# Feed-forward weights loaded as float into the weight ring, and three stages of an eight-core mixture kernel put in other places

## The chip, the cores and the metric

The kernel runs on the 8 cores of one Trainium2 chip. Each core works alone on half of one of four sequences, 2048 tokens of its own; nothing is exchanged between cores. The time is the device time of the slowest core, in microseconds (us), median of several runs.

## The reference

```python
xn = layernorm(x)                                   # x: [4, 4096, 1024] float32
a  = linear_attention(xn, Wq, Wk, Wv, Wo, ...)      # elu+1 features, 16 heads of 64
x1 = layer_norm(xn + a, g1, beta1)
y  = relu(x1 @ W1 + b1) @ W2 + b2                   # dense feed-forward, 1024 -> 4096 -> 1024
A  = layer_norm(x1 + y, g2, beta2)
h  = mod(int(xn[:, 0] + xn[:, 1]), 8)               # each token goes to experts h and h+1
F  = sum over the token's two experts e of 0.5 * (relu(xn @ W1e + b1e) @ W2e + b2e)
out = x + A + F
```

Each of the 8 experts has the same sizes as the dense feed-forward: two matrices of 1024 x 4096, 32 MB as float32, 16 MB as bf16.

## The kernel before

A core first normalizes x and computes K, V and Q in 32 groups of 128 tokens (phase A, until 420 us). Then come attention and, mixed with it, the first expert stage (until 636 us). After that a list, `STAGES`, sets what TensorE does: 22 stages, the first being the one inside attention. Each stage is one feed-forward over some blocks of 128 tokens.

- `(FEED, 0, f)` is the dense feed-forward over 4 of the core's own 16 blocks, f = 0 to 3. Its output is added to x1, normalized, and added to `out`.
- `(A, par, i)`, `(B, par, i)` and `(C, par, i)` are expert slots of 4, 2 and 1 blocks, for experts of parity par. Which expert a slot serves is worked out on the chip. Its token rows are gathered from `xnd`, and its output is scattered into `out` with an add. In the text the slots are called A01, B03, C00 and so on, and the feed stages FEED0 to FEED3.

Every stage has 32 chunks (line 1084: the first matrix, 8 matmuls each) and 64 pieces (line 1106: the second matrix, one matmul per block). It takes its weights from `ring`, 16 units of 128 x 4096 bf16 that fill 128 KB of each partition. There is one ring and no second copy: unit u of the next stage is loaded into its place once this stage has used its unit u (`unit_used`). The loads of stage k+1 are thus issued while stage k runs, the last at its end. GpSimd issues them (`gpsimd_unit`), all through one software queue:

- for an expert slot, an indirect DMA from float32 weights that converts to bf16 on the way (line 501). If a slot has the same expert as the slot just before it in `STAGES`, every row's index is out of bounds and nothing is moved; behind a feed stage the load is always made.
- for a feed stage, a plain DMA from `f1b` and `f2b` (line 498). These are bf16 copies of the dense weights in DRAM, made in phase A by 16 DMAs (line 612, one each after the key sums of groups 3 to 18).
- no load at all for a feed stage that directly follows a feed stage (`loads_weights`).

Into the same queue GpSimd puts the adding stores of outputs: `gpsimd_scatter` for slots (line 581), `gpsimd_add_rows` for a feed stage (line 595). The four row stores of a feed stage are issued during the next stage, between the unit loads of the one after it, at unit numbers that `unit_at` gives. The outputs stand in buffers `ye`. Up to the last feed stage four of them are used in turn, and VectorE may not write an output block (`vector_out`, line 1759) until the buffer's last store has landed (`ye_st`). VectorE's writing is also what empties the PSUM banks that the first chunks of the next stage need.

SyncE loads x, stores `xnd`, copies x into `out`, zeroes spare rows (lines 738 and 740), and for feed stages loads x1 rows into `ye`.

Of the kernel before, what the change touches and what calls it, by code (L numbers as in the profile page):

```python
# [40 lines left out]
FIRST_BLK = (0, 8, 16)  # L41


STAGES = ((A, 0, 1), (FEED, 0, 0), (C, 0, 0), (FEED, 0, 1), (B, 0, 3), (FEED, 0, 2), (B, 1, 3),
          (FEED, 0, 3),
          (B, 0, 0), (B, 0, 1), (C, 0, 1), (C, 0, 2), (B, 0, 2), (A, 0, 0),
          (A, 1, 1),
          (B, 1, 0), (B, 1, 1), (C, 1, 1), (C, 1, 2), (B, 1, 2), (A, 1, 0), (C, 1, 0))
NST = len(STAGES)
NSLOT = 18  # L50
# [2 lines left out]
def is_feed(k):  # L53
    return STAGES[k][0] == FEED

# [27 lines left out]
def loads_weights(k):  # L83
    return k < NST and not (is_feed(k) and is_feed(k - 1))
# [50 lines left out]

def b2_at(s):
    return 1 if 1 <= s <= FEED_SLOTS else (0 if s == 0 else (s - FEED_SLOTS + 1) % 2)


FEED_SLOTS = slot_of(FEED_END + 1)  # L140
# [65 lines left out]
class Mem:  # L206
# [13 lines left out]
    def dram(self):  # L220
        nc = self.nc
        dt = lambda n, s: nc.dram_tensor(n, s, F32, kind="ExternalInput").ap()
        self.xs = dt("xs", [L, D])
        self.wk = dt("wk", [D, D])
        self.wv = dt("wv", [D, D])
        self.wq = dt("wq", [D, D])
        self.wo = dt("wo", [D, D])
        self.f1u = dt("f1u", [HALF_UNITS * 128, 4096])
        self.f2u = dt("f2u", [HALF_UNITS * 128, 4096])
        self.ew1u = dt("ew1u", [NEXP * HALF_UNITS * 128, 4096])  # L230
        self.ew2u = dt("ew2u", [NEXP * HALF_UNITS * 128, 4096])
        self.b1_pp = dt("b1_pp", [128, FFC])
        self.eb1_pp = dt("eb1_pp", [NEXP * 128, FFC])
        self.eb2 = dt("eb2", [NEXP, D])
        self.bq_pp = dt("bq_pp", [128, KC])
        self.bv_pp = dt("bv_pp", [128, KC])
        self.bk_row = dt("bk_row", [1, D])
        self.bo_c = dt("bo_c", [128, 8])
        self.bf_rows = dt("bf_rows", [128, D])
        self.rows1 = dt("rows1", [128, 2 * D])  # L240
        self.beta2_rows = dt("beta2_rows", [128, D])
        self.g2_rows = dt("g2_rows", [128, D])
        self.ident_c = dt("ident_c", [128, 128])
        self.tri_c = dt("tri_c", [128, 128])
        self.ones_c = dt("ones_c", [128, 128])
        self.e2_c = dt("e2_c", [16, NPAIR * 128])
        self.cv_c = dt("cv_c", [128, CV_N])
        self.out = nc.dram_tensor("out", [ROWS, D], F32, kind="ExternalOutput").ap()
        self.xnd = nc.dram_tensor("xnd", [ROWS, D], BF16, kind="Internal").ap()
        self.sp3 = nc.dram_tensor("sp3", [3, D], BF16, kind="Internal").ap()  # L250
        self.f1b = nc.dram_tensor("f1b", [HALF_UNITS * 128, 4096], BF16, kind="Internal").ap()
        self.f2b = nc.dram_tensor("f2b", [HALF_UNITS * 128, 4096], BF16, kind="Internal").ap()
        self.cd = nc.dram_tensor("cd", [TOWN, D], BF16, kind="Internal").ap()
        self.x1d = nc.dram_tensor("x1d", [TOWN, D], F32, kind="Internal").ap()

# [108 lines left out]
    def sems(self):  # L364
        al = self.nc.alloc_semaphore
        self.dve_own = al("dve_own")
        self.act_own = al("act_own")

        self.sp_c = al("sp_c")
        self.beta2_in = al("beta2_in")  # L370
        self.ones_in = al("ones_in")
        self.id_in = al("id_in")
        self.wk_in = [al("wk_in0"), al("wk_in1")]
        self.wv_in = al("wv_in")
        self.wq_in = al("wq_in")
        self.wo_in = al("wo_in")
        self.fb_st = al("fb_st")
        self.zt_rdy = al("zt_rdy")
        self.spare_in = al("spare_in")

        self.x_in = [al(f"x_in{i}") for i in range(6)]
        self.st_v = al("st_v")
        self.st_r0 = al("st_r0")
        self.xn_rdy = al("xn_rdy")
        self.xn_st = [al(f"xn_st{i}") for i in range(4)]
        self.x_out = al("x_out")
        self.bb_in = al("bb_in")
        self.bb_rdy = al("bb_rdy")
        self.sp3_st = al("sp3_st")
        self.bo3_in = al("bo3_in")  # L390
        self.bf_in = al("bf_in")
        self.xn_tr = al("xn_tr")
        self.xT_rdy = al("xT_rdy")

        self.k_mm = al("k_mm")
        self.v_mm = al("v_mm")
        self.k_max = al("k_max")
        self.k_exp = al("k_exp")
        self.k_rdy = al("k_rdy")
        self.v_cp = al("v_cp")  # L400
        self.kv_mm = al("kv_mm")
        self.ks_acc = al("ks_acc")
        self.q_mm = al("q_mm")
        self.q_exp = al("q_exp")
        self.q_elu = al("q_elu")

        self.oh_rdy = al("oh_rdy")
        self.rk_mm = al("rk_mm")
        self.rk_cp = al("rk_cp")
        self.tb_rdy = al("tb_rdy")  # L410
        self.tb_mm = al("tb_mm")
# [12 lines left out]
        self.at_mm = al("at_mm")
        self.row1_in = al("row1_in")
        self.xr_in = [al(f"xr_in{i}") for i in range(3)]
        self.xr_n = al("xr_n")
        self.l1_add = al("l1_add")
        self.l1_v = al("l1_v")
        self.l1_r0 = al("l1_r0")  # L430
        self.l1_out = al("l1_out")
        self.l1_bf = al("l1_bf")
        self.c_st = [al(f"c_st{i}") for i in range(2)]
        self.x1_st = [al(f"x1_st{i}") for i in range(4)]

        self.w_in = [al(f"w_in{i}") for i in range(UNITS)]
        self.xsl_in = al("xsl_in")
        self.c_in = al("c_in")
        self.xsl_tr = al("xsl_tr")
        self.xsl_T = al("xsl_T")  # L440
        self.b1_in = [al(f"b1_in{i}") for i in range(4)]
        self.b2_in = [al("b2_in0"), al("b2_in1")]
        self.eh_mm = al("eh_mm")
        self.eh_rl = al("eh_rl")
        self.ey_mm = al("ey_mm")
        self.ey_cp = al("ey_cp")
        self.ye_st = [al(f"ye_st{i}") for i in range(5)]

        self.g2_in = al("g2_in")
        self.r_in = [al(f"r_in{i}") for i in range(4)]  # L450
        self.r_add = al("r_add")
        self.l2_v = al("l2_v")
        self.l2_r0 = al("l2_r0")
        self.o_rdy = al("o_rdy")
# [24 lines left out]
def gpsimd_unit(m, g, k, u):  # L479
# [12 lines left out]
    sem = m.w_in[place(k, u)]  # L492
    h = u % HALF_UNITS
    if is_feed(k):
        src = m.f1b if u < HALF_UNITS else m.f2b
        if u == 0:
            g.wait_ge(m.fb_st, 16 * UNITS)
        g.dma_start(out=dst, in_=src[h * 128:(h + 1) * 128, :]).then_inc(sem, 16)
    else:
        c = slot_of(k) * HALF_UNITS + h  # L500
        g.indirect_dma_start(  # L501
            out=dst, out_offset=None, in_=m.ew1u if u < HALF_UNITS else m.ew2u,
            in_offset=bass.IndirectOffsetOnAxis(ap=m.idx[:, c:c + 1].bitcast(U32), axis=0),
            bounds_check=m.last_row, oob_is_err=False).then_inc(sem, 16)
# [100 lines left out]
        g.tensor_add(m.ksum[:], m.ksum[:], m.ktm[i % 2][:]).then_inc(m.ks_acc, 1)  # L605


def gpsimd_feed_weights(m, g, u):

    h = u % HALF_UNITS  # L610
    src, dst = (m.f1u, m.f1b) if u < HALF_UNITS else (m.f2u, m.f2b)
    g.dma_start(out=dst[h * 128:(h + 1) * 128, :],
                in_=src[h * 128:(h + 1) * 128, :]).then_inc(m.fb_st, 16)


ROWS_AT = 26
UNITS_AT = 24

# [1 line left out]
def gpsimd_program(m, g):  # L620
# [10 lines left out]
    for i in range(NG):  # L631
        gpsimd_ksum(m, g, i)
        if i == 0:
            for k in range(KC):
                g.dma_start(out=m.wq_sb[:, k * D:(k + 1) * D],
                            in_=m.wq[k * 128:(k + 1) * 128, :]).then_inc(m.wq_in, 16)
        if 3 <= i < 3 + UNITS:
            gpsimd_feed_weights(m, g, i - 3)
        if i == 6:
            g.dma_start(out=m.e2_sb[:], in_=m.e2_c).then_inc(m.wo_in, 16)  # L640
            g.dma_start(out=m.tri[:], in_=m.tri_c).then_inc(m.wo_in, 16)
# [31 lines left out]
            gpsimd_scatter(m, g, 0)  # L673
        gpsimd_unit(m, g, 1, u)
    gpsimd_b1(m, g, stage_of(3))
    gpsimd_rows(m, g, 2)
    for k in range(1, NST):
        if not is_feed(k - 1) and k > 1:
            gpsimd_scatter(m, g, k - 1)
# [11 lines left out]
def gpsimd_stage(m, g, k):  # L691
# [3 lines left out]
    for u in range(UNITS):  # L695
# [4 lines left out]
        if is_feed(k - 1):  # L700
            for blk in range(4):
                if u == unit_at(k, 9 + 5 * blk):
                    gpsimd_add_rows(m, g, k - 1, blk)
        if is_feed(k) and u == 13:

            g.wait_ge(m.r_add, STAGES[k][2] + 1)
            gpsimd_b2_in(m, g, k + 1)
# [69 lines left out]
def sync_program(m, y):  # L777
# [55 lines left out]
    for k in range(1, FEED_END + 1):  # L833
        if is_feed(k):
            if k > 1:
                sync_feed_rows(m, y, k)
                y.wait_ge(m.ey_cp, 2 * k)
            y.dma_start(out=m.bf[:], in_=m.bf_rows).then_inc(m.bf_in, 16)
            sync_feed_x1(m, y, k)
            if k == 1:  # L840
                y.wait_ge(m.ey_cp, 2)
# [922 lines left out]
def vector_feed_out(m, v, k, half, ys):  # L1764
    f = STAGES[k][2]
    sl = slice(half * 512, (half + 1) * 512)
    if half == 0:
        v.wait_ge(m.bf_in, 16 * (f + 1))
        for blk in range(4):
            j = ye_at(k, blk)  # L1770
            v.wait_ge(m.r_in[j], 16 * (f + 1))
# [341 lines left out]
```

## Time and profile before

| | us |
|---|---|
| median of 3 runs | 2207.68 |
| fastest of the 3 runs | 2203.72 |
| the profiled execution, whole | 2204.76 |
| its slowest core (core 1), first to last instruction | 2203.0 |
| fastest core (core 6) | 2134.4 |
| FEED0 begins on core 1 (first chunk after attention) | 636 |
| B01 begins on core 1 | 1372 |

Core 1 is shown throughout. All stage times are read from its record, from the first chunk of one stage to the first chunk of the next.

### The profile page before, as it was taken

How to read it: one execution, taken by the hardware profiler on the slowest of the kernel's cores; microseconds unless marked ns; L12 is line 12 of the kernel's file. 1: busy time of each engine (PE TensorE's matmuls, PEld its weight loads, DVE VectorE, ACT ScalarE, POOL GpSimd, SP SyncE). 2: the span in 40 equal slices, each digit the busy share in tenths (PEclk: the TensorE clock that was granted, in tenths of full speed). 3: DMA queues.
4: the chain of work that ended last, by engine and by line, in shares of the span. 5: the costliest groups of instructions: out<-in, count | busy, mean ns of one | idle time of the engine just before them, and what ended most of it. 6: DMA issues, size and time to landing. Idle time of an engine off the chain costs nothing.

```text
span 2203.0 us, 31521 instructions; the slowest of 8 cores (2134.4 to 2203.0 us)
## 1 busy us (share of the span) xinstructions
PE 1994.1 (91%) x11800; PEld 1053.7 (48%) x11800; DVE 581.5 (26%) x1145; ACT 561.9 (26%) x1075; POOL 575.0 (26%) x570
## 2 busy tenths in 40 slices
PE   4987889999999929997996999979999999999996
PEld 2433334433344504463463456666444466666444
DVE  4644667367730400140131023000000000000000
ACT  1433334343222203022120302232111222222301
POOL 3221114300131211121121224354312133463211
PEclk9988989999999969998998999989999999999998
DMA  9999985768999999999999998121589992121785
GB/s 211 137 172 170 144 149 96 143 143 177 225 297 249 175 252 247 181 195 287 205 175 255 253 179 150 35 59 40 98 152 165 172 169 54 35 50 25 132 150 102
DMA packets 94984, 347.30 MB, mean 158 GB/s; under 512 B 32835, under 2 KB 36451, under 8 KB 69366
## 3 DMA queue, kind: packets, MB, share of 16 engines
q0 software_dynamic: 70576, 274.75, 67.1%
q1 hardware_dynamic: 24262, 70.54, 11.2%
q8 instruction: 99, 1.62, 0.3%
q14 instruction: 47, 0.39, 0.1%
HBM read 791.98 MB, written 73.41 MB: 393 GB/s over the span
## 4 chain that ended last, share of the span: by engine, by line
PE 74%; DMA 7%; another core or an unknown queue 7%; DVE 4%; issue 3%; SPq 2%; ACT 2%; POOL 1%; DVEq 0%; ACTq 0%; POOLq 0%
PE ps L1084 33%; PE ps L1106 28%; DMA out<-ye 4%; PE ps L946 3%; PE ps L929 3%; PE ps L1053 2%; PE ps L883 2%; SPq L738 1%; DMA wv_sb<-wv 1%; DMA xnd<-xo 1%; PE ps L1067 1%; PE ps L933 0%; ACT he L1919 0%; PE ps L1036 0%
## 5 line engine op out<-in xcount | busy, mean ns | idle before, releaser
L1084 PE MATMUL ps<-xT,ring 128*128 128x512 bf16 (+2 forms) x5632 | 782.1, 302 | 96.8 <-DVE ye L1759 57.5
L1106 PE MATMUL ps<-ring,he 128*128 128x512 bf16 x3456 | 767.5, 381 | 18.8 <-DMA ring<-ew2u,idx 17.7
L1084 PEld LDWEIGHTS ps<-xT,ring 128*128 128x128 bf16 x5632 | 496.6, 100 | 379.0 <-issue 116.9
L1106 PEld LDWEIGHTS ps<-ring,he 128*128 128x128 bf16 x3456 | 336.2, 98 | 417.9 <-issue 30.0
L1919 ACT ACTIVATE he<-ps,b1s 128x256 bf16<-128x256 f32 (+2 forms) x576 | 272.3, 486 | 953.2 <-PE ps L1084 856.9
L501 POOL DMA_INDIRECT ring<-ew2u,idx x144 | 146.1, 1015 | 567.2 <-PE ps L1106 479.7
L501 POOL DMA_INDIRECT ring<-ew1u,idx x144 | 146.1, 1014 | 375.3 <-PE ps L1084 340.1
L1738 DVE COPY xT<-ps 128x1024 bf16<-128x1024 bf16 x54 | 37.1, 691 | 724.8 <-PE ps L1067 695.5
L1759 DVE SCALAR_TENSOR_TENSOR ye<-ps,b2s 128x512 f32<-128x512 f32 x76 | 48.8, 685 | 440.7 <-PE ps L1106 288.2
L1919 ACT ACTIVATE he<-ps,b_sb 128x512 bf16<-128x512 f32 x128 | 88.0, 687 | 295.2 <-PE ps L1084 293.2
L605 POOL TENSOR_TENSOR ksum<-ksum,ktm 128x1024 f32<-128x1024 f32 x31 | 69.9, 2256 | 278.3 <-DVE ktm L1590 278.3
L581 POOL DMA_INDIRECT out<-ye,idt x38 | 60.4, 1589 | 177.6 <-PE ps L1084 65.3
L883 PE MATMUL ps<-xnw,wq_sb 128*128 128x512 bf16 x256 | 68.5, 416 | 35.8 <-ACT q_sb L1869 35.8
L929 PE MATMUL ps<-wk_sb,xnw 128*128 128x512 bf16 x256 | 61.8, 397 | 12.3 <-DMA wk_sb<-wk 6.5
L1888 ACT ACTIVATE ktm<-ps 128x512 bf16<-128x512 f32 x64 | 38.1, 597 | 135.8 <-DVE kmax L1586 135.3
L1778 DVE TENSOR_TENSOR ye<-ye,ps 128x512 f32<-128x512 f32 x32 | 19.8, 681 | 164.8 <-PE ps L1106 164.8
L929 PE MATMUL ps<-wk_sb,xoT 128*128 128x512 bf16 x256 | 59.5, 387 | 3.1 <-ACT ktm L1888 3.1
L946 PE MATMUL ps<-wv_sb,xnw 128*128 128x512 bf16 x256 | 59.5, 387 | 1.8 <-ACT vtm L1895 1.0
L1053 PE MATMUL ps<-g_sb,q_sb 128*128 128x512 bf16 x256 | 60.8, 380 | 0.0
L883 PEld LDWEIGHTS ps<-xnw,wq_sb 128*128 128x128 bf16 x256 | 24.9, 104 | 74.9 <-issue 53.4
L946 PE MATMUL ps<-wv_sb,xoT 128*128 128x512 bf16 x256 | 58.0, 379 | 0.0
L1590 DVE SCALAR_TENSOR_TENSOR ktm<-ktm,kmax 128x1024 bf16<-128x1024 bf16 x32 | 39.2, 1225 | 31.2 <-ACT ktm L1888 29.6
(213 smaller groups left out, 1125.3 us busy)
## 6 DMA issues: line engine op xcount, KB each, us to landing
ring<-f1b POOLq DMA_DIRECT2D x32, 1024.0 KB
ring<-f2b POOLq DMA_DIRECT2D x32, 1024.0 KB
xt<-xs SPq DMA_DIRECT2D x32, 512.0 KB, 21.3
f1b<-f1u POOLq DMA_DIRECT2D x8, 1024.0 KB, 19.2
out<-xs SPq DMA_DIRECT2D x16, 512.0 KB, 29.5
f2b<-f2u POOLq DMA_DIRECT2D x8, 1024.0 KB, 18.5
xr<-xs SPq DMA_DIRECT2D x16, 512.0 KB, 10.6
x1d<-x SPq DMA_DIRECT2D x16, 512.0 KB, 10.2
```

Of the source, the lines that this page charges most:

```text
L501: g.indirect_dma_start(out=dst, out_offset=None, in_=m.ew1u if u < HALF_UNITS else m.ew2u, in_offset=bass.IndirectOffsetOnAxis(ap=m.idx[:, ...
L581: g.indirect_dma_start(out=m.out, out_offset=bass.IndirectOffsetOnAxis(ap=m.idt[:, c:c + 1].bitcast(U32), axis=0), in_=m.ye[j][:], in_offs ...
L605: g.tensor_add(m.ksum[:], m.ksum[:], m.ktm[i % 2][:]).then_inc(m.ks_acc, 1)
L883: ins = t.matmul(m.ps[7][:], m.wq_sb[:, k * D + n * 128:k * D + (n + 1) * 128], m.xnw[tt % 3][:, k * 512:(k + 1) * 512], start=(k == 0), s ...
L929: t.matmul(ps[hh][:], xn_lhs(m, k, g), m.wk_sb[:, k * D + hh * 512:k * D + (hh + 1) * 512], start=(k == 0), stop=False)
L946: ins = t.matmul(m.ps[2 + hh][:], xn_lhs(m, k, g), m.wv_sb[:, k * D + hh * 512:k * D + (hh + 1) * 512], start=(k == 0), stop=(k == KC - 1))
L1053: ins = t.matmul(m.ps[b][:], m.q_sb[tt][:, p * 512 + o:p * 512 + o + 128], m.g_sb[:, p * D + hh * 512:p * D + (hh + 1) * 512], start=False ...
L1084: ins = t.matmul(m.ps[b][:, 0:w], wt[:, o:o + 128], m.xT[:, c * 512:c * 512 + w], start=(c == 0), stop=(c == KC - 1))
L1106: ins = t.matmul(m.ps[ys[blk]][:], m.he[:, o:o + 128], wt[:, (c % 8) * 512:(c % 8 + 1) * 512], start=(c == 0), stop=(c == FFC - 1))
L1590: v.scalar_tensor_tensor(k[:], k[:], 1.0, km[:], op0=OP.min, op1=OP.add).then_inc(m.k_rdy, 1)
L1759: ins = v.scalar_tensor_tensor(m.ye[j][:, sl], m.ps[ys[blk]][:], 0.5, b2[:, sl], op0=OP.mult, op1=OP.add)
L1919: a.activation(m.he[:, n * 512:n * 512 + w], m.ps[b][:, 0:w], AF.Relu, bias=bias[:, n:n + 1]).then_inc(m.eh_rl, 1)
```

## The change

Three things are changed.

1. `f1b` and `f2b` are gone, with the 16 copies in phase A. A feed stage's units are loaded from the float32 weights `f1u` and `f2u`, converting on the way.
2. `STAGES` is reordered. Before: A01, FEED0, C00, FEED1, B03, FEED2, B13, FEED3, B00 ... A00, A11, B10. After: A01, FEED0, FEED1, B03, FEED2, C00, FEED3, B00 ... A00, B13, A11, B10. FEED1 uses the weights that FEED0 has left in the ring, so the feed weights are loaded three times, not four.
3. The row of biases `bf` is not loaded again for FEED1, and waits that counted stages are adapted.

```diff
-STAGES = ((A, 0, 1), (FEED, 0, 0), (C, 0, 0), (FEED, 0, 1), (B, 0, 3), (FEED, 0, 2), (B, 1, 3),
-          (FEED, 0, 3),
+STAGES = ((A, 0, 1), (FEED, 0, 0), (FEED, 0, 1), (B, 0, 3), (FEED, 0, 2), (C, 0, 0), (FEED, 0, 3),
           (B, 0, 0), (B, 0, 1), (C, 0, 1), (C, 0, 2), (B, 0, 2), (A, 0, 0),
-          (A, 1, 1),
+          (B, 1, 3), (A, 1, 1),
           (B, 1, 0), (B, 1, 1), (C, 1, 1), (C, 1, 2), (B, 1, 2), (A, 1, 0), (C, 1, 0))
...
+def bf_loads(k):
+    return sum(is_feed(i) and loads_weights(i) for i in range(k + 1))
...
     if is_feed(k):
-        src = m.f1b if u < HALF_UNITS else m.f2b
-        if u == 0:
-            g.wait_ge(m.fb_st, 16 * UNITS)
+        src = m.f1u if u < HALF_UNITS else m.f2u
         g.dma_start(out=dst, in_=src[h * 128:(h + 1) * 128, :]).then_inc(sem, 16)
...
-        if 3 <= i < 3 + UNITS:
-            gpsimd_feed_weights(m, g, i - 3)
...
     gpsimd_b1(m, g, stage_of(3))
-    gpsimd_rows(m, g, 2)
...
-        if is_feed(k) and u == 13:
+        if is_feed(k) and not is_feed(k + 1) and u == 13:
...
+            if loads_weights(k):
                 y.wait_ge(m.ey_cp, 2 * k)
-            y.dma_start(out=m.bf[:], in_=m.bf_rows).then_inc(m.bf_in, 16)
+                y.dma_start(out=m.bf[:], in_=m.bf_rows).then_inc(m.bf_in, 16)
...
-        v.wait_ge(m.bf_in, 16 * (f + 1))
+        v.wait_ge(m.bf_in, 16 * bf_loads(k))
```

On GpSimd, before, around the stage C00: the last two units of C00's own weights, then its successor FEED1's units with FEED0's four row stores among them, then C00's scatter.

```order
L501 DMA ring<-ew2u,idx 128x4096 x2
L534 DMA b1s_134<-eb_pp,idb 128x32
L498 DMA ring<-f1b 128x4096 x7
L595 DMA out<-ye_110 128x1024
L498 DMA ring<-f1b 128x4096
L498 DMA ring<-f2b 128x4096 x2
L595 DMA out<-ye_111 128x1024
L498 DMA ring<-f2b 128x4096
L558 DMA xsl<-xnd,idt 128x1024 x2
L498 DMA ring<-f2b 128x4096 x2
L595 DMA out<-ye_112 128x1024
```

On GpSimd, after, around the same stage C00, which now stands between FEED2 and FEED3.

```order
L499 DMA ring<-ew2u,idx 128x4096 x2
L532 DMA b1s_135<-eb_pp,idb 128x32
L496 DMA ring<-f1u 128x4096 x7
L593 DMA out<-ye_112 128x1024
L496 DMA ring<-f1u 128x4096
L496 DMA ring<-f2u 128x4096 x2
L593 DMA out<-ye_113 128x1024
L496 DMA ring<-f2u 128x4096
L556 DMA xsl<-xnd,idt 128x1024 x2
L496 DMA ring<-f2u 128x4096 x2
L593 DMA out<-ye_110 128x1024
```

The pattern is the same, seven units ahead of the first row store, but the seven are now float loads, and the stores are FEED2's. C00's output buffer is `ye0` before and `ye2` after, in both cases that of the first of these stores.

On GpSimd, before and after, in phase A (the key sums of groups 1 to 5).

```order
L605 TENSOR_TENSOR ksum<-ksum,ktm_93 128x1024
L605 TENSOR_TENSOR ksum<-ksum,ktm_92 128x1024
L605 TENSOR_TENSOR ksum<-ksum,ktm_93 128x1024
L612 DMA f1b<-f1u 32x16384
L605 TENSOR_TENSOR ksum<-ksum,ktm_92 128x1024
L612 DMA f1b<-f1u 32x16384
```

```order
L603 TENSOR_TENSOR ksum<-ksum,ktm_93 128x1024
L603 TENSOR_TENSOR ksum<-ksum,ktm_92 128x1024
L603 TENSOR_TENSOR ksum<-ksum,ktm_93 128x1024
L603 TENSOR_TENSOR ksum<-ksum,ktm_92 128x1024
L603 TENSOR_TENSOR ksum<-ksum,ktm_93 128x1024
```

The copies that stood behind the key sums of groups 3 to 18 are gone, and nothing has taken their place.

## Rows read from the trace of the kernel before

**Rows 1.** Span and granted TensorE clock of the slowest core.
```profile
core 1: 2203.0 us, clock 0.957
```

**Rows 2.** Windows of core 1, one per stage, FEED0 to A11 and B10 (C00 second).
```profile
core 1: us, PE busy (x) PEld busy (x) DVE busy (x) ACT busy (x) POOL busy (x), PEclk, DMA share, GB/s
...
636.00:747.00 111.00, 110.88 (x519) 50.37 (x520) 9.73 (x13) 22.00 (x32) 28.45 (x28) 1.00 1.01 230
747.00:826.00 79.00, 37.43 (x354) 23.19 (x352) 24.93 (x50) 12.29 (x40) 16.61 (x24) 0.73 1.00 227
826.00:940.00 114.00, 113.59 (x530) 51.67 (x531) 9.26 (x12) 22.00 (x32) 17.55 (x17) 0.98 0.99 213
940.00:1013.00 73.00, 57.55 (x417) 39.22 (x416) 26.58 (x52) 16.36 (x40) 16.24 (x24) 0.92 1.01 219
1013.00:1127.00 114.00, 114.00 (x530) 51.58 (x529) 9.34 (x12) 21.98 (x32) 19.14 (x18) 0.98 1.01 227
1127.00:1203.00 76.00, 57.65 (x418) 39.28 (x416) 26.62 (x52) 16.36 (x40) 16.24 (x24) 0.91 1.01 221
1203.00:1316.00 113.00, 113.00 (x531) 51.47 (x530) 9.29 (x12) 22.02 (x32) 21.14 (x20) 0.99 1.02 222
1316.00:1372.00 56.00, 56.00 (x400) 38.16 (x398) 24.86 (x49) 16.37 (x40) 24.47 (x23) 1.00 0.96 166
1568.00:1680.00 112.00, 112.00 (x544) 51.80 (x543) 7.14 (x11) 21.98 (x32) 23.19 (x22) 1.00 0.88 154
1680.00:1792.00 112.00, 112.00 (x534) 51.34 (x532) 6.96 (x12) 21.99 (x32) 26.27 (x24) 1.00 1.02 172
1792.00:1850.00 58.00, 56.62 (x401) 38.17 (x400) 5.74 (x9) 14.85 (x32) 25.30 (x23) 1.00 0.55 96
```

**Rows 3.** Two short windows in which bf16 units are what lands (same columns).
```profile
1015.00:1035.00 20.00, 20.00 (x87) 8.70 (x86) 0.00 (x0) 7.13 (x11) 5.33 (x4) 0.92 0.99 296
803.00:825.00 22.00, 0.00 (x0) 0.00 (x0) 0.00 (x0) 0.00 (x0) 0.55 (x1) 0.58 1.00 320
```

**Rows 4.** Timeline of stage C00 (747 to 826), three rows of it.
```profile
762.23 0.92 POOL L595 DMA_DIRECT2D out<-ye  x1 [0.25 <-issue]
...
825.57 1.29 DVE L1759 SCALAR_TENSOR_TENSOR ye<-ps,b2s 128x512 f32<-128x512 f32 x2 [37.68 <-DMA out<-ye]
...
826.41 4.00 PE L1084 MATMUL ps<-xT,ring 128*128 128x512 bf16 x9 [23.69 <-DVE ye L1759]
```

**Rows 5.** Timeline of stage B03 (940 to 1013), two rows of it.
```profile
962.13 0.91 POOL L595 DMA_DIRECT2D out<-ye  x1
...
1011.97 1.89 DVE L1759 SCALAR_TENSOR_TENSOR ye<-ps,b2s 128x512 f32<-128x512 f32 x3 [8.96 <-DMA out<-ye]
```

**Rows 6.** Timeline of phase A: SyncE's longest issue, then TensorE's two longest holes.
```profile
122.38 28.89 SPq L738 DMA_DIRECT2D xnd<-zt  x1
...
159.44 3.57 PE L883 MATMUL ps<-xnw,wq_sb 128*128 128x512 bf16 x8 [10.20 <-ACT q_sb L1869]
...
195.81 3.48 PE L883 MATMUL ps<-xnw,wq_sb 128*128 128x512 bf16 x8 [9.75 <-ACT q_sb L1869]
```

**Rows 7.** Timeline of phase A, TensorE: starts of the key groups around both holes.
```profile
139.80 3.62 PE L929 MATMUL ps<-wk_sb,xnw 128*128 128x512 bf16 x16
...
164.51 3.83 PE L929 MATMUL ps<-wk_sb,xnw 128*128 128x512 bf16 x16
...
176.62 3.62 PE L929 MATMUL ps<-wk_sb,xnw 128*128 128x512 bf16 x16
...
200.02 3.62 PE L929 MATMUL ps<-wk_sb,xnw 128*128 128x512 bf16 x16
```

**Rows 8.** DMA queues, 60 to 290 us: packets, MB, share of 16 engines; issues.
```profile
q0 software_dynamic: 1231, 16.04, 63.0%
q1 hardware_dynamic: 8108, 19.96, 35.4%
...
xt<-xs SPq DMA_DIRECT2D x16, 512.0 KB, 36.9
```

More of the change, by code:

```diff
@@ L250, in dram @@
         self.sp3 = nc.dram_tensor("sp3", [3, D], BF16, kind="Internal").ap()
-        self.f1b = nc.dram_tensor("f1b", [HALF_UNITS * 128, 4096], BF16, kind="Internal").ap()
-        self.f2b = nc.dram_tensor("f2b", [HALF_UNITS * 128, 4096], BF16, kind="Internal").ap()
         self.cd = nc.dram_tensor("cd", [TOWN, D], BF16, kind="Internal").ap()
@@ L376, in sems @@
         self.wo_in = al("wo_in")
-        self.fb_st = al("fb_st")
         self.zt_rdy = al("zt_rdy")
@@ L605, in gpsimd_ksum @@
         g.tensor_add(m.ksum[:], m.ksum[:], m.ktm[i % 2][:]).then_inc(m.ks_acc, 1)
[L608 to L613, printed above, removed]
 ROWS_AT = 26
```

## The prediction

> **What bounds the kernel now.** I read the spans of the cores first: the slowest, core 1, takes 2203.0 us [rows 1]; the execution took 2204.76 us, 1.8 us more. All that follows is on core 1.
>
> Then the windows, one per stage [rows 2]. The reader should compare two columns, PE busy and DMA share. An undisturbed stage of four blocks takes 112 us, one of two blocks 56 us. The feed stages take 113 to 114 us, so TensorE nearly fills them. But the slots between them do not run at TensorE's pace: C00 has 37 us of matmul and takes 79, B03 has 58 and takes 73, B13 has 58 and takes 76. In all seven windows from 636 to 1316 the DMA share is 0.99 to 1.02: the 16 DMA engines never rest. There the kernel is bound by DMA, and a stage that TensorE finishes early waits for the queue.
>
> Third, the timeline, for how the queue becomes a wait. In C00 GpSimd issues FEED0's first row store at 762.23. VectorE's output of C00 needs that buffer and starts at 825.57, 63 us later, released by that store; FEED1's first matmul follows at 826.41 [rows 4]. B03 shows the same: the store issued at 962.13 releases VectorE at 1011.97, 50 us later [rows 5]. The store itself is half a unit of data. It is late because everything issued before it in the one software queue lands first: the rest of this slot's own weights, then the next stage's first units.
>
> **What a unit costs.** A unit is 1.05 MB in the ring. While only float units and a few stores move (the A11 stage) the engines are full and land 172 GB/s [rows 2], so a float unit costs 1.05 / 0.172 = 6.1 us. Where bf16 units land, the rate is 296 and 320 GB/s [rows 3], so one costs 3.3 to 3.6 us, say 3.5. A set of 16 is 98 us of all engines as float and 56 us as bf16. Check: C00 with FEED1, B03 with FEED2, B13 with FEED3 are pairs of 79+114, 73+114 and 76+113 = 187 to 193 us of full DMA, say 190. Each holds a float set, a bf16 set, and other traffic (four row stores, four loads of x1 rows, row gathers, scatters): 190 - 98 - 56 = 36 us, of which I give 27 to the feed stage and 9 to the slot.
>
> The new operation, a plain DMA from float32 `f1u` into the ring, is not in the trace. It lies between the two: 6.1 us if the conversion costs what the indirect load's does, 3.5 us if it runs like the plain bf16 load. I take 6.1, since it reads the same 2 MB and writes the same 1 MB as the indirect load.
>
> At this point a rule can be weighed. The float units read 2.1 MB in 6.1 us, 344 GB/s, and the bf16 units 1.05 MB in 3.5 us, 300 GB/s. The Trainium skill, "DMA: Bandwidth & Descriptors", section Bandwidth, gives about 358 GB/s of HBM for each core when both cores of a pair stream; an estimate by that page is 5.9 us for a float unit, and the five sets below would then be 16 us shorter. The measured rate is kept.
>
> **Part 1, phase A.** The 16 copies are 63% of the 16 engines over 60 to 290 us, 145 us of engine time, and with the rest of the traffic the engines are at 98% [rows 8]; a load of x takes 36.9 us to land there. SyncE is stuck for 28.89 us in issuing one store [rows 6]. Groups of keys, normally 12.1 us apart (164.51 to 176.62), are 24.7 and 23.4 us apart at two places [rows 7]; the holes of 10.20 and 9.75 us in TensorE lie there [rows 6]. The excess is 12.6 + 11.3 = 24 us. It goes if DMA is its cause. VectorE has the routing arithmetic to do in the same groups, and some of it now runs in these holes, so I take 20 us. Bounds: 5 us (VectorE is late next) to 30 us (the excess and what smaller holes add). GpSimd's 16 issues were beside other work and count nothing.
>
> **Part 2, FEED0 with float weights.** Its first units were issued from 588 on as attention frees their places, with DMA full. In the 48 us to 636 about 3.6 float units can land instead of 7 or 8. The other 12.4 need 76 us and the 27 us of other traffic, 103 us, and the last is needed 103 us into FEED0 (15 units at 6.9 us, 111 us / 16). It just fits: +2 us, bounds 0 and 10.
>
> **Part 3, FEED1 behind FEED0.** No load, and no wait between the two. But FEED1's loads for B03 can only begin when its own first unit is used. From there to the end of B00 the DMA engines are again never idle, so I sum engine time and not stage time: float sets for B03, FEED2, C00, FEED3 and B00, 5 x 98 = 490 us. Others: 27 + 9 with FEED1 and B03, 27 + 6 with FEED2 and C00, 27 with FEED3, and three row stores of 2.6 us in B00 (0.52 MB at about 200 GB/s), together 104 us. With 7 us until the first unit is free and about 3 us from the last landing to the next stage: 604 us from the start of FEED1 to the start of B01. TensorE would need 111 + 56 + 113 + 28 + 113 + 56 = 477 us, so DMA it is. Before, from the same point (747, the end of FEED0) to 1372 [rows 2] it was 625 us. So -21 us, with B13 no longer in it.
>
> How it falls on stages: at C00's start about 12 of its own units are not loaded (73 us). Behind them come FEED3's first seven units (43 us), and then the store that frees C00's buffer (2.6 us): C00 takes about 122 us where it took 79. The same steps for before, 8 float units, 7 bf16 units and the store, give 76 for 79 measured, so the queue is read rightly to some 4 us. B03 stays at 70 to 73 us (4 float units, then 6 float units and two stores: 66, and the same 4 or so). B00 starts with about 11 units missing and takes about 79 us where it took 56.
>
> **Part 4, B13 between A00 and A11.** It has its own 56 us there (+56). It shares no weights with A11: by the reference's inputs B13 serves expert 3 and A11 expert 7 on every core, so both are loaded. A11's load now falls into B13's 56 us, not into A00's 112 us. After A00's tail of two units and four stores of the scatter, about 5 units of A11 have landed when A11 starts; TensorE needs one per 6.9 us and gets one per 6.1, so A11 does not wait. But B10's load starts later: 11 units of A11 (67 us) and other traffic (9 us) leave 35 us of A11's 111, so B10 starts with 10 units missing, 61 us plus 7 for the last pieces, 68 us where it took 58: +10 us, bounds 0 and 20.
>
> **Sum.** -20 + 2 - 21 + 56 + 10 = +27 us. I add 4 us for the slack that the check on C00 showed, which B10's wait has as well: +31. From the profiled 2204.8 us that is 2236 us. The median of the runs is 2207.68, 3 us above the profiled one; I forecast 2236.
>
> **The rivals.**
>
> Dearer float units: with nothing but float loads in flight on all cores, a unit costs 6.4 us, not 6.1. A pace like that is in reach: B00's window moves 166 GB/s [rows 2], 6.3 us a unit. It costs 5 x 16 x 0.3 = 24 us, and B10 5 us more; with only 10 us from phase A, 2236 + 24 + 5 + 10 = 2275. From 6.3 us on, with phase A's smaller gain, it is slower than before by over 2%. The place is C00, at 130 us or more. For it speaks that the sum has no slack in DMA; against it A11's window, where all cores load floats too. Chance 0.30.
>
> The store is not behind the seven units of FEED3: if C00's wait ends with its own weights, FEED3 starts 43 us earlier, but then FEED3 must wait for units itself; at best 2236 - 43 = 2193. Against it stands the agreement on rows 4. Chance 0.10.
>
> Phase A gives more, twice the excess that I count, 45 us and not 20: 2211. The engines' 98% over 230 us [rows 8] speaks for it, the routing arithmetic on VectorE against it. Chance 0.07.
>
> The plain float load runs at the bf16 load's pace, 3.5 us a unit: three sets cost 42 us less each, 2236 - 126 = 2110. The cheap end of the unknown operation; the amount read speaks against it. Chance 0.05.
>
> **How the numbers follow.** The forecast has 0.48, with its own range 2212 to 2256. From 2207.7, 2% is 44 us, about what a measurement of this kernel can tell from no change: faster below 2164, slower above 2252. Faster takes the last rival, 0.05. Slower takes the first, 0.30, and 0.02 of the forecast's upper end. The rest, 0.63, is within 2%. The range reaches from 2193, the second rival's time, to 2277, a little over the first's; outside are the cheap load and the far tails.
>
> **What would show it.** In the changed kernel's profile: key groups 12 us apart but for VectorE's; FEED1 at 111 us right behind FEED0; C00 at about 122 us, its output released by a row store issued some 100 us before; DMA share near 1 from FEED1 to B00; B00 near 79 us; B13 at 56 us; B10 near 70 us. The prediction is wrong if a float feed unit does not cost 6.1 us, if the copies were not what holds phase A, or if FEED0 has to wait for its own weights.

## The result and the profile after

The changed kernel takes 2323.34 us (median of 4 runs, 2312.84 to 2338.95), 1.0517 times the kernel before, 95% interval 1.0444 to 1.0591. The profiled execution took 2320.84 us, 84.8 us more than the forecast of 2236 and outside its range of 2193 to 2277. It is slower, as the likeliest case had it, but by far more. In some executions of any version one die or both run at a lower granted clock; the ratios here leave such executions out, the medians do not.

The stages of core 1, the slowest core in both profiles, from the first chunk of one to the first chunk of the next:

| stage (us) | before | forecast | after |
|---|---|---|---|
| phase A, until attention's first chunk | 420 | 400 | 395 |
| attention with A01 | 216 | 216 | 230 |
| FEED0 | 111 | 113 | 154 |
| FEED1 to B01 | 625 from 747, with B13 | 604 | 622 |
| of it C00 | 79 | 122 | 127 |
| of it B03 | 73 | 70 to 73 | 75 |
| of it B00 | 56 | 79 | 81 |
| B01 to the end of A00 | 308 | 308 | 311 |
| B13 | 76, between feed stages | 56 | 60 |
| A11 | 111 | 111 | 111 |
| B10 | 58 | 68 | 83 |
| B11 to the last piece | 337 | 337 | 337 |

The windows of the kernel after, core 1, one per stage; the columns are those of [rows 2]. The first is attention, then FEED0, FEED1, B03, FEED2, C00, FEED3, B00, and at the end A00, B13, A11, B10.

```profile
395.00:625.00 230.00, 207.20 (x940) 84.54 (x940) 144.17 (x273) 70.09 (x113) 19.63 (x24) 0.98 0.84 180
625.00:779.00 154.00, 115.36 (x543) 52.64 (x544) 12.30 (x17) 22.60 (x33) 14.62 (x13) 0.87 0.64 125
779.00:891.00 112.00, 112.00 (x534) 51.39 (x533) 30.20 (x55) 23.16 (x40) 22.30 (x20) 1.00 0.90 160
891.00:966.00 75.00, 57.29 (x416) 39.07 (x414) 26.45 (x52) 16.33 (x40) 15.19 (x23) 0.91 1.01 169
966.00:1079.00 113.00, 113.00 (x526) 51.16 (x525) 8.85 (x12) 21.98 (x32) 19.14 (x18) 0.98 1.02 182
1079.00:1206.00 127.00, 46.67 (x351) 28.52 (x349) 25.60 (x51) 12.38 (x40) 16.41 (x24) 0.65 1.02 174
1206.00:1320.00 114.00, 113.31 (x531) 51.33 (x532) 9.03 (x11) 21.99 (x32) 19.50 (x19) 0.99 0.98 172
1320.00:1401.00 81.00, 61.32 (x400) 39.31 (x397) 24.62 (x49) 16.32 (x40) 26.12 (x24) 0.91 1.02 174
...
1601.00:1712.00 111.00, 111.00 (x528) 50.80 (x527) 5.74 (x9) 21.98 (x32) 25.07 (x24) 1.00 0.93 162
1712.00:1772.00 60.00, 57.80 (x419) 39.18 (x417) 7.14 (x11) 14.81 (x32) 26.33 (x24) 1.00 1.02 165
1772.00:1883.00 111.00, 111.00 (x528) 50.80 (x527) 5.76 (x9) 21.98 (x32) 23.19 (x22) 1.00 1.01 173
1883.00:1966.00 83.00, 61.83 (x403) 39.45 (x401) 7.14 (x11) 14.82 (x32) 26.11 (x24) 0.90 1.02 173
60.00:200.00 140.00, 135.26 (x742) 62.94 (x739) 81.60 (x171) 63.55 (x112) 29.01 (x15) 0.99 0.51 125
```

Three readings. The last row is phase A: the DMA share is 0.51, and TensorE is busy for 135 of 140 us. From B03 to B00 the DMA share is at least 0.98, as in [rows 2], but now at 169 to 182 GB/s and not at 213 to 227: only float units move. And in FEED0 TensorE stands still for 38 us at a DMA share of 0.64. That share is a mean of two different parts, which shorter windows of core 1 show:

```profile
625.00:724.00 99.00, 60.42 (x272) 26.79 (x272) 2.52 (x5) 22.60 (x33) 10.66 (x11) 0.81 0.98 189
724.00:779.00 55.00, 54.94 (x271) 25.85 (x272) 9.78 (x12) 0.00 (x0) 3.96 (x2) 0.97 0.03 10
677.00:724.00 47.00, 9.46 (x44) 4.11 (x42) 0.00 (x0) 2.75 (x4) 0.00 (x0) 0.64 0.93 184
```

Until 724 the engines are full, with FEED0's last units, A01's scatter and rows; then they have nothing to do, since FEED1 needs no load. All that was asked for has landed 99 us into FEED0. What matters is the order in which it landed.

What TensorE waits for stands in the timeline of FEED0: SyncE's issues, and TensorE's transposes of FEED1's token rows.

```profile
660.34 16.22 SPq L761 DMA_DIRECT2D ye<-x1d  x4
676.64 0.57 SPq L830 DMA_DIRECT2D beta<-beta_rows  x1
677.41 0.37 SPq L747 DMA_DIRECT2D xsl<-cd  x1
...
724.06 1.01 PE L1055 MATMUL ps<-ident,xsl 128*128 128x128 bf16 x8 [37.60 <-DMA xsl<-cd]
```

TensorE transposes the next stage's rows during the present one. FEED0's next stage is now FEED1, whose rows come over SyncE. There the load stands behind the four loads of x1 rows, and these wait until A01's scatter has landed, which itself lies in the software queue behind FEED0's float units. So it is issued at 677, and with float units in flight it lands at 724, as the last of all.

At the end of attention ScalarE converts x1 to bf16 into one of two buffers and must wait for the store of the one before last. The three casts that wait:

```profile
602.04 1.04 ACT L1900 CAST lnb<-x 128x1024 bf16<-128x1024 f32 x1 [13.64 <-DMA cd<-lnb]
617.46 1.04 ACT L1900 CAST lnb<-x 128x1024 bf16<-128x1024 f32 x1 [13.98 <-DMA cd<-lnb]
632.72 1.04 ACT L1900 CAST lnb<-x 128x1024 bf16<-128x1024 f32 x1 [13.82 <-DMA cd<-lnb]
```

The first two of these waits delay VectorE's last normalizations, and with them the copies of FEED0's transposed rows, for which TensorE waits:

```profile
625.49 8.46 PE L1072 MATMUL ps<-xT,ring 128*128 128x512 bf16 x32 [14.87 <-DVE xT L1726]
```

The wait in C00 is the one that was forecast. FEED2's first row store is issued at 1104.19 and releases VectorE at 1205.16, 101 us later; compare [rows 4].

```profile
1104.19 0.91 POOL L593 DMA_DIRECT2D out<-ye  x1 [0.25 <-issue]
...
1205.16 1.29 DVE L1747 SCALAR_TENSOR_TENSOR ye<-ps,b2s 128x512 f32<-128x512 f32 x2 [58.67 <-DMA out<-ye]
...
1205.99 6.18 PE L1072 MATMUL ps<-xT,ring 128*128 128x512 bf16 x22 [44.81 <-DVE ye L1747]
```

### The profile page after: what moved, and what is told of

Same layout as the page of the kernel before. It is cut to its first block, busy times and chain, and to the rows that moved or that the text cites. A ratio compares the mean times of both kernels' runs of the same rounds, so it can differ in the third digit from the quotient of the medians.

```text
span 2319.2 us, 31451 instructions; the slowest of 8 cores (2252.7 to 2319.2 us)
## 1 busy us (share of the span) xinstructions
PE 2013.8 (87%) x11800; PEld 1060.2 (46%) x11800; DVE 581.8 (25%) x1144; ACT 560.8 (24%) x1075; POOL 562.9 (24%) x538
## 4 chain that ended last, share of the span: by engine, by line
PE 73%; another core or an unknown queue 10%; DMA 8%; DVE 4%; issue 2%; ACT 1%; POOL 0%; DVEq 0%; SPq 0%; ACTq 0%; POOLq 0%
PE ps L1072 30%; PE ps L1094 27%; PE ps L934 4%; PE ps L917 4%; PE ps L871 2%; DMA xsl<-cd 2%; DMA out<-ye,idt 2%; DMA out<-ye 2%; PE ps L1041 2%; DMA cd<-lnb 2%; PE ps L1055 1%; PE ps L921 1%; DMA wk_sb<-wk 0%; DMA xt<-xs 0%
## 5 line engine op out<-in xcount | busy, mean ns | idle before, releaser
L1094 PE MATMUL ps<-ring,he 128*128 128x512 bf16 x3456 | 781.5, 386 | 43.4 <-DMA ring<-ew2u,idx 41.6
L1055 PE MATMUL ps<-ident,xsl 128*128 128x128 bf16 x432 | 34.9, 227 | 50.9 <-DMA xsl<-cd 37.6
L556 POOL DMA_INDIRECT xsl<-xnd,idt x38 | 39.9, 1050 | 83.5 <-PE ps L1055 73.6
L1055 PEld LDWEIGHTS ps<-ident,xsl 128*128 128x128 bf16 x432 | 29.9, 102 | 64.2 <-issue 53.8
```

What stands on the lines that cost most here:

```text
L1055: ins = t.transpose(m.psb[b][:, c * 128:(c + 1) * 128], m.xsl[:, blk * D + c * 128:blk * D + (c + 1) * 128], m.ident[:])
L1094: ins = t.matmul(m.ps[ys[blk]][:], m.he[:, o:o + 128], wt[:, (c % 8) * 512:(c % 8 + 1) * 512], start=(c == 0), stop=(c == FFC - 1))
```

## The experiments

Times beside a label are those of its profiled execution; ratios are to the kernel before on the same chip. The kernel before: 2204.76 us. The kernel after: 2320.84 us.

| run | profiled us | ratio (95% interval) |
|---|---|---|
| e1_rows_first | 2295.77 | 1.0339 (1.0301 to 1.0377) |
| e2_float_only | 2369.40 | 1.0739 (1.0710 to 1.0768) |
| e3_order_only | 2199.20 | 0.9949 (0.9913 to 0.9985) |
| e4_order_bf16_rows | 2192.01 | 0.9962 (0.9933 to 0.9991) |
| e5_stores_first | 2286.24 | 1.0350 (1.0241 to 1.0458) |
| e6_c00_late | 2195.75 | 0.9949 (0.9912 to 0.9985) |
| e7_b13_end | 2212.72 | 0.9997 (0.9966 to 1.0028) |
| e8_ring_copies | 2199.83 | 1.0002 (0.9960 to 1.0044) |
| e9_copies_apart | 2187.81 | 0.9859 (0.9813 to 0.9904) |
| e10_units_held | 2301.78 | none: 2 executions only |

### FEED1's rows loaded first (e1_rows_first)

```diff
         if is_feed(k):
-            if k > 1:
+            if k > 1 and not is_feed(k - 1):
                 sync_feed_rows(m, y, k)
+            if k == 1 and is_feed(2):
+                sync_feed_rows(m, y, 2)
```

> The changed kernel with one edit on SyncE: FEED1's token rows (xsl<-cd) are loaded before FEED0's x1 rows, so that this load no longer stands behind the waits for A01's scatter. Theory 1 (FEED0's 37.6 us hole is that row load, issued late and landing late): FEED0 shrinks from 154 us to about 115, the rest stays, 2283 us. Theory 2 (FEED0 is short of its own float weights, and the row load only happens to end last): the hole moves to a wait for ring units and FEED0 stays above 135, 2305 us or more.

Median 2281.82 us. FEED0 took 115 us, FEED1 111, C00 125, B00 80. In the timeline of its slowest core the row load is issued at 634 and TensorE hardly waits for it:

```profile
634.09 0.55 SPq L747 DMA_DIRECT2D xsl<-cd  x1
...
685.86 0.61 PE L1057 MATMUL ps<-ident,xsl 128*128 128x128 bf16 x8 [0.49 <-DMA xsl<-cd]
```

It still takes long to land, but has 50 us to do so. Theory 1 holds: 39 us of FEED0 were the place of one load in SyncE's order. FEED0's own float weights cost 3 to 4 us (115 against 111), near the forecast's +2. Until 686 the engines are full here too (share 1.02 from 624 to 686), so the edit moves no bytes away; it changes which of them land first.

### The two halves of the change (e2_float_only, e3_order_only)

e2 is the kernel before with float units and without copies, e3 the kernel after with the bf16 copies back. The core of the two edits:

```diff
 # e2, in the kernel before
-        src = m.f1b if u < HALF_UNITS else m.f2b
-        if u == 0:
-            g.wait_ge(m.fb_st, 16 * UNITS)
+        src = m.f1u if u < HALF_UNITS else m.f2u
...
-        if 3 <= i < 3 + UNITS:
-            gpsimd_feed_weights(m, g, i - 3)
 # e3, in the kernel after: the same lines the other way round
```

> The kernel before, in its old order of stages, with the feed weights loaded as float and without the 16 copies. Theory 1 (a float unit costs 6.2 us of all DMA engines against 3.5 for a bf16 one, and the engines are full from FEED0 to B00): B01 begins near 1540 us instead of 1372, phase A is 25 us shorter, attention 14 us longer, 2370 us in all. Theory 2 (the order of the stages is what costs, the float loads are hidden): phase A's gain is all there is, about 2185 us.

> The changed kernel with the bf16 copies of the feed weights back in phase A: only the order of the stages is changed. Theory 1 (float units are what costs): phase A is back at 420 us, attention back at 216, FEED1 to B01 takes 525 to 530 us instead of 622, B10 still about 83 us, 2200 us in all. Theory 2 (the order costs it: the late row load of FEED1 and B13 in front of A11): above 2260 us.

Medians 2369.07 and 2197.84 us. In e2 attention takes 229 us, FEED0 150, and the windows of C00, FEED1 and B03 read:

```profile
775.00:873.00 98.00, 35.42 (x347) 22.49 (x345) 25.52 (x51) 12.29 (x40) 16.33 (x24) 0.73 1.02 171
873.00:987.00 114.00, 114.00 (x533) 51.90 (x532) 8.87 (x12) 21.98 (x32) 18.88 (x17) 0.98 1.01 180
987.00:1103.00 116.00, 61.64 (x415) 39.54 (x413) 26.52 (x52) 16.35 (x40) 16.26 (x24) 0.79 1.02 170
```

B03 takes 116 us where it took 73 [rows 2]. B01 begins at 1535, against the 1540 expected. FEED0 has a hole here too, though nothing was moved: C00's rows, gathered through GpSimd's queue, are late behind the float units.

```profile
720.49 1.01 PE L1063 MATMUL ps<-ident,xsl 128*128 128x128 bf16 x8 [35.34 <-DMA xsl<-xnd,idt]
```

In e3 the same stages as in the kernel after are short again; FEED0 takes 112 us and shows no hole, though SyncE's order is unchanged. Its windows of B03 and C00:

```profile
859.00:917.00 58.00, 58.00 (x420) 39.65 (x419) 26.38 (x52) 16.25 (x40) 14.63 (x22) 1.00 1.02 238
...
1028.00:1098.00 70.00, 34.73 (x350) 22.48 (x347) 25.73 (x51) 12.27 (x40) 16.41 (x24) 0.76 1.01 239
```

In e3 the row load is issued at 666.78, and the transposes at 694.26 no longer wait for it, so it landed in under 28 us, where it took 46 in the kernel after. So the loss is the float units', not the order's: the order alone is 0.5% faster than before. It saves one load of the feed weights, and B13 before A11 gives most of it back (B10 takes 82 us). Adding float units to that order costs 2323.34 - 2197.84 = 126 us.

### Rows first with bf16 units (e4_order_bf16_rows)

The edit of e1 on e3.

> The kernel with only the order changed (bf16 copies back) and with FEED1's rows loaded before FEED0's x1 rows on SyncE. Theory 1: with bf16 units the row load lands soon enough anyway, so this edit gives 5 us or so here, 2195 us. Theory 2 (the row load stands behind SyncE's waits whatever the units are): it gives as much as with float units, 35 us less than the same kernel without it.

Median 2192.8 us, 5 us under e3's, with overlapping intervals. FEED0 takes 112 us in both, so whatever the 5 us are, they are not FEED0's, and e4's ratio to the kernel before is not lower than e3's. The late row load is harmless with bf16 units and costs 39 us with float units.

### Is it the place in the queue, or the queue's throughput? (e5_stores_first)

Built on e1. During C00 the four row stores of FEED2 are issued before FEED3's units:

```diff
+    early = is_feed(k - 1) and blocks_of(k) == 1
     for u in range(UNITS):
+        if early and u == 0:
+            for blk in range(4):
+                gpsimd_add_rows(m, g, k - 1, blk)
         if loads_weights(k + 1):
             gpsimd_unit(m, g, k + 1, u)
...
-        if is_feed(k - 1):
+        if is_feed(k - 1) and not early:
```

> The kernel with float units, new order and FEED1's rows loaded early (2282 us), with one edit on GpSimd: during C00 the four row stores of FEED2 are issued ahead of FEED3's first unit, not behind its seventh. Theory 1 (throughput: the engines are full from FEED1 to B00, the order in the queue only moves the waiting about): C00 falls from 125 us to about 85, FEED3 and B00 take it back as waits for their own weights, B01 begins at the same time within 6 us, 2280 us. Theory 2 (the place of the store in the queue is what costs the 43 us): C00 falls to 85 us and nothing is given back, 2240 us.

Median 2291.46 us, with an interval that contains e1's ratio. C00, FEED3 and B00 on its slowest core:

```profile
1038.00:1138.00 100.00, 45.24 (x354) 27.19 (x353) 26.08 (x51) 12.28 (x40) 17.79 (x25) 0.69 1.02 177
1138.00:1259.00 121.00, 115.27 (x526) 51.81 (x525) 8.49 (x10) 21.98 (x32) 17.85 (x18) 0.96 1.02 181
1259.00:1358.00 99.00, 67.34 (x403) 41.02 (x401) 25.02 (x50) 16.35 (x40) 26.17 (x24) 0.84 0.98 168
```

C00 falls by 25 us, not by the 40 expected, and FEED3 with B00 take 6 and 19 us more. The stores wait for FEED2's normalized output and are issued at 1049.69 to 1074.18; the output of C00 then starts at 1120.27, and now FEED3's first matmul waits for its own unit:

```profile
1137.67 2.72 PE L1078 MATMUL ps<-xT,ring 128*128 128x512 bf16 x6 [17.28 <-DMA ring<-f1u]
```

B01 begins at 1358 us, in e1 at 1359. Theory 1 holds: between FEED1 and B00 the time is the sum of what the engines must move, and an earlier store only decides which stage shows the wait.

### Where the odd slots stand (e6_c00_late, e7_b13_end)

Both on e4. e6 exchanges C00 and B13, e7 moves B13 between A10 and C10:

```diff
 # e6
-          (FEED, 0, 1), (B, 0, 3), (FEED, 0, 2), (C, 0, 0), (FEED, 0, 3),
+          (FEED, 0, 1), (B, 0, 3), (FEED, 0, 2), (B, 1, 3), (FEED, 0, 3),
-          (B, 1, 3), (A, 1, 1),
+          (C, 0, 0), (A, 1, 1),
 # e7
-          (B, 1, 3), (A, 1, 1),
-          ..., (A, 1, 0), (C, 1, 0))
+          (A, 1, 1),
+          ..., (A, 1, 0), (B, 1, 3), (C, 1, 0))
```

> The kernel with bf16 feed weights, new order and early rows (2193 us), with C00 and B13 exchanged: B13 stands between FEED2 and FEED3, C00 between A00 and A11. Theory 1 (at both places the DMA engines set the time, so only sets of weights count, not the width of the slot): B13 takes about 75 us where C00 took 75, C00 takes about 30 where B13 took 60, and B10 takes that back (105 to 115 us instead of 84), 2193 us within 8. Theory 2 (each slot's wait is its own): B10 stays at 84 us and the kernel gains 30 us, 2163.

> The same kernel (2193 us) with B13 moved to stand between A10 and C10, so that A11's load has A00's 112 us to itself again. Theory 1 (B10's extra 25 us come from A11's load having only B13's 56 us ahead of it): B10 is back at 58 us, C10 waits 20 us for a load that has only B13's 56 us, 2185 us. Theory 2 (B13's cost is its own wherever it stands): no change, 2193 us.

e6: median 2194.07 us, e4's within 2. B13 takes 77 us between the feed stages. The windows of C00, A11 and B10 are 42, 111 and 99 us, together 252, where e4 has B13, A11 and B10 with 60 + 111 + 84 = 255:

```profile
1585.00:1627.00 42.00, 34.21 (x355) 23.89 (x354) 6.54 (x10) 10.65 (x32) 25.79 (x24) 0.88 1.02 166
1627.00:1738.00 111.00, 111.00 (x528) 50.81 (x527) 5.16 (x8) 21.66 (x32) 22.09 (x22) 1.00 1.02 173
1738.00:1837.00 99.00, 68.74 (x404) 41.59 (x402) 7.14 (x11) 14.96 (x32) 26.13 (x24) 0.82 0.99 171
```

A slot of one block in place of two changes nothing where the engines are full. (C00 took 42, not 30, and B10 99, not 105 to 115; the sum is what was forecast.)

e7: median 2212.28 us, 19 more than e4 where 8 less was expected. B10 is back at 60 us, as theory 1 said, but C10 takes 70 and not 50:

```profile
1697.00:1757.00 60.00, 57.80 (x398) 38.76 (x397) 5.75 (x9) 14.84 (x32) 25.33 (x23) 0.97 0.51 91
2067.00:2124.00 57.00, 56.27 (x393) 37.83 (x392) 5.06 (x8) 14.84 (x32) 23.23 (x21) 1.00 0.99 168
2124.00:2194.00 70.00, 41.67 (x321) 24.25 (x319) 2.83 (x4) 11.11 (x32) 4.18 (x3) 0.73 1.02 178
```

The mechanism was right and the size was not: I had let 9 units of C10's land in B13's 57 us. The engines are full through all 70 us of C10 at 178 GB/s, 12.5 MB, which is about 11 units and the two stores of B13's output, so only some 5 units had landed before. B13's window moved 9.6 MB; what was not C10's went to A10's scatter and the tail of B13's own load, the same kind of traffic that I also set too low in the forecast. The three slots take 187 us together where e4 has 178 (60 + 84 + 34). Of the other 10 us of the difference 4 lie before attention; the rest is spread over stages that the edit does not touch and stays unexplained.

### Copies written from the ring (e8_ring_copies)

On e4: FEED0 loads float units, phase A has no copies, and SyncE writes the bf16 units from the ring to DRAM once FEED0's last unit has landed.

```diff
+                for u in (15,) + tuple(range(15)):
+                    y.wait_ge(m.w_in[place(1, u)], unit_count(1, u))
+                    h = u % HALF_UNITS
+                    dst = m.f1b if u < HALF_UNITS else m.f2b
+                    y.dma_start(out=dst[h * 128:(h + 1) * 128, :],
+                                in_=ring_at(m, 1, u)).then_inc(m.fb_st, 16)
```

> The same kernel (2193 us), but FEED0's units are loaded as float, the 16 copies in phase A are gone, and the bf16 copies for FEED2 and FEED3 are written from the ring to DRAM by SyncE once FEED0's last unit has landed, where the DMA engines have nothing to load until FEED1 frees units. Theory 1: phase A gains 25 us, attention and FEED0 lose 13 and 3 to the float units, the 16 stores (about 50 us of the engines) end before FEED1 is well under way and cost nothing, 2184 us. Theory 2 (the stores delay B03's load by what they take): B03 grows by 30 us or more, 2210 us.

Median 2205.41 us, ratio 1.0002. Phase A ends at 397 (23 us gained), attention takes 229 (12 lost), FEED0 116 (4 lost), and B03 80 where e4 has 57 (23 lost). The copies are not free: with them the DMA share of FEED1 rises to 0.96 and B03's load ends late.

```profile
742.00:853.00 111.00, 110.47 (x518) 50.83 (x527) 30.07 (x54) 23.16 (x40) 20.19 (x20) 1.00 0.96 213
853.00:933.00 80.00, 57.23 (x413) 39.17 (x415) 26.18 (x51) 16.32 (x40) 15.21 (x23) 0.88 1.01 215
```

Neither theory has it whole. Phase A, attention and FEED0 came as theory 1 says, B03 nearly as theory 2 says.

### Copies kept apart from SyncE's stores (e9_copies_apart)

On e4, with nothing added or taken away in phase A:

```diff
-        if 3 <= i < 3 + UNITS:
-            gpsimd_feed_weights(m, g, i - 3)
+        if 3 <= i < 9 or 14 <= i < 24:
+            gpsimd_feed_weights(m, g, i - 3 if i < 9 else i - 8)
```

> The kernel with bf16 feed weights, new order and early rows (2193 us), with the 16 copies of phase A kept away from groups 9 to 13, where SyncE zeroes the spare rows and starts copying x: six copies in groups 3 to 8, ten in groups 14 to 23. Theory 1 (phase A's two holes in groups 11 and 13 come from copies and SyncE's stores meeting there): both holes go, attention begins 15 to 24 us earlier, 2175 us. Theory 2 (the 145 us of copying are too much for phase A wherever they stand): holes open later, attention begins at 415 to 420 us, 2190 us.

Median 2189.92 us, where 2175 was expected; ratio 0.9859 (0.9813 to 0.9904), the lowest of all versions, where e4 has 0.9962 (0.9933 to 0.9991). On its slowest core attention begins at 406, in e4 at 420; over the eight cores it is 399 to 408 against 414 to 425. The window 60 to 200 us of e4, then of e9:

```profile
60.00:200.00 140.00, 117.97 (x652) 55.36 (x651) 67.37 (x139) 55.91 (x98) 31.18 (x23) 0.92 0.96 161
```

```profile
60.00:200.00 140.00, 135.92 (x760) 63.80 (x757) 82.40 (x172) 63.34 (x111) 32.70 (x21) 1.00 0.91 166
```

That is 18 us more of matmul in the same 140 us. In this window e9 issues 6 copies and e4 issues 9; the other ten of e9 come from 205 us on. Over the whole of phase A both make 16 copies, and e9's is 14 us shorter. So it is not the total copied that opened the holes but that copies ran during SyncE's burst of stores, from some 123 us on. The six copies still meet the start of the burst: SyncE is stuck for 20.07 us in issuing one store at 124.60. One new hole of 4.8 us opens late in phase A, which is a part of why the gain is 14 us and not 24.

Not all of the 14 us reach the end: in the profiled executions 4 are left (2187.81 against 2192.01), as B03, B00, B01 and B10, stages with full DMA or close behind it, take 2 to 4 us more each than in e4. On the same chip e10 took longer than e1 in B03, C00, B00 and B10 too, and the kernel before had a median of 2225.36 us there against 2208.18 on e4's chip. Whether this is the chip or a price of the later copies no run separates.

### FEED0's units held back (e10_units_held)

On e1, to tell what makes attention longer:

```diff
-        if i in (24, 26, 28, 30):
-            gpsimd_unit(m, g, 1, i // 2 - 12)
-    for u in range(4, UNITS):
+    g.wait_ge(m.l1_out, NBLK)
+    for u in range(UNITS):
```

> The kernel with float units, new order and early rows (2282 us), with FEED0's units held back until attention's last x1 block is normalized. Theory 1 (attention is 13 us longer because FEED0's float units slow the bf16 stores of x1 that ScalarE's buffers wait for): attention is back at 216 to 218 us, and FEED0, which now starts with an empty ring, takes about 140 us instead of 115, 2295 us. Theory 2 (attention's 13 us have another cause): attention stays at 229 us.

Profiled execution 2301.78 us. Attention takes 223 us, but the first chunk of FEED0 now waits 7.45 us for its first unit; without that it would have been 216.

```profile
619.38 8.75 PE L1073 MATMUL ps<-xT,ring 128*128 128x512 bf16 x32 [7.45 <-DMA ring<-f1u]
```

In e1, where attention takes 229 us, ScalarE's casts into `lnb` wait 40.8 us for their stores in all (3 waits); here the waits for stores are gone. The view of the tile `lnb`, e1 and then e10, idle time of ScalarE before it:

```profile
  DVE x L1693: 42.1, 8
  DMA cd<-lnb: 40.8, 3
```

```profile
  DVE x L1692: 56.5, 11
```

Theory 1 holds: attention's 13 us are float units of FEED0 slowing SyncE's small stores. The other versions agree: with bf16 units in FEED0 the waits are 21 to 23 us and attention takes 216 to 217 (before, e3, e4, e9), with float units 41 to 42 us and 229 to 230 (after, e1, e8). Holding the units back moves the cost to FEED0 (133 us plus the 7).

## Why the prediction was wrong, point by point

- What bounds the kernel, and that the slots between feed stages wait for the software queue: right. e5 and e6 show that it is the sum of the traffic that counts there.
- The price of a float feed unit, 6.1 us: right. From B03 to B00 the engines run at 169 to 182 GB/s, mostly 172 to 174.
- Phase A, -20 us: right, -25 by the table. The two groups of keys that stood 24 and 23 us apart [rows 7] are 11.9 us apart; the routing arithmetic opened no new hole. e9 shows further that most of the price was the meeting with SyncE's stores, 14 of the 25 us.
- Attention, 0 us: wrong, +14 us. No term stood for it. The prediction counted FEED0's early float units only for FEED0, and not for the x1 stores that run beside them in the other queue.
- FEED0, +2 us: this is the step that failed most. Its own weights did just fit (e1: 115 us), but the step gave a time by which it must land to the weight loads alone. FEED1's token rows are a load too. It went from GpSimd's gather for C00 to SyncE's load for FEED1, behind two waits, and must land some 60 us into FEED0. The sum counted the bytes of rows (in its 27 us of other traffic), but it asked only when the last weight unit is due, 103 us into FEED0. The row load landed 99 us into FEED0, the time in which by the forecast all of it would land, and was needed 38 us earlier. Its place in the order cost 39 us (e1), and the whole step was 41 us off. e2 shows that the move was not even needed for such a wait: in the old order C00's rows are late behind float units by 35 us.
- FEED1 to B01, 604 us: mechanism right, size 18 us short, measured 622. The mis-sized term is the other traffic. The view of the DMA queues of the kernel after, from 786 to 1395 us, gives packets and MB, then for each queue packets, MB and share of the engines:

```profile
DMA packets 18895, 105.60 MB, mean 173 GB/s; under 512 B 2883, under 2 KB 2931, under 8 KB 8625
...
q0 software_dynamic: 15793, 95.73, 94.7%
q1 hardware_dynamic: 3072, 9.44, 5.3%
```

  The window moves 105.6 MB at 173 GB/s. Five sets are 80 x 1.05 = 84 MB, so the others are 21.6 MB, 125 us at that rate and not 104. (This takes one rate for both; the view does not give the units' own.) The 36 us per pair came out of a difference in which bf16 units at 3.5 us were to my mind the least sure number; no run here shows which of its terms was off.
- B13, +56 us: 60. A11: 111 as forecast.
- B10, +10 us: mechanism right, measured +25, and again the other traffic was too low, as e7's C10 shows.
- The sum: -11 (phase A with attention) + 43 - 3 (FEED1 to B01 against 625) + 3 + 60 + 25 = +117; 2204.8 + 117 = 2322, measured 2320.8. Of the 86 us beyond the forecast's +31, 41 are FEED0's, 18 those of FEED1 to B01, 15 B10's and 14 attention's; phase A's 5 us more of gain and the small rest nearly cancel. The 4 us that the forecast added as slack belong to no stage that shows them.
- The rivals: the dear float unit was given 0.30 and its sign came true, but not its cause, since units cost what was forecast. The larger gain in phase A, 45 us, did not come: it was 25. The cheap unit is refuted by 172 to 174 GB/s with engines that never rest, the store that is not behind FEED3's units by the 101 us that FEED2's first row store takes in C00.

## What to carry to other kernels

When a stage is moved, list every load that belongs to it, and for each the queue, what stands ahead of it there, and when it must have landed. A mean DMA share over a stage can hide that the engines are full until the load that matters has landed and idle after it; read it up to the wait. A saturated DMA queue turns small loads and stores, a megabyte of rows or a half-megabyte store, into waits of tens of us, in the other queue as well. Where the engines are full, add up traffic over the whole stretch and count every byte of it; where each wait shows is of no account. Before removing a copy, try moving it away from the burst that it collides with: here moving it gave 14 us of phase A (ratio 0.986 where 0.996 stood without the move), while taking it out gave 25 us of phase A and cost 126 us in all, because the units had then to be loaded as float.

## What the runs showed of the hardware that I had not expected

Loads and stores of SyncE's queue are slowed by float units in GpSimd's queue far more than by bf16 ones. A 1 MB row load was issued at 677 and landed at 724, 47 us, in a window with a DMA share of 0.93; in e3, beside bf16 units, the same load in the same place took under 28 us. The casts into `lnb` waited 40.8 us for stores in e1, for three waits; in the kernel before the same view reads:

```profile
  DMA cd<-lnb: 23.3, 3
```

The packets differ in time, not in size. GpSimd's queue in the kernel before, 803 to 825 us (bf16 units, [rows 3]), then in the kernel after, 1085 to 1165 us (float units), in packets, MB and share:

```profile
q0 software_dynamic: 1035, 7.03, 99.8%
```

```profile
q0 software_dynamic: 1973, 13.62, 100.2%
```

Both have 6.8 to 6.9 KB a packet; of the 16 engines' time a packet takes 339 ns in the first and 650 ns in the second.

The Trainium skill, "DMA: Bandwidth & Descriptors", section Queues, rings and completion order, says that each DMA engine goes round the queues that have work packet by packet, finishing a whole packet before it turns; that fits, since a float unit's packets hold the engine longer, but no run here separates the packet's time from the number of packets in flight.
